# An LSTM over 16 segments on eight cores: fine steps fed back as fp16 differences, and a shorter first sweep

**Profiler page.** The page is one execution under the profiler, slowest core; times in us unless marked ns, Lnnn a source line. Parts: engine busy times, 40 slices in busy tenths (PEclk is TensorE's granted clock), DMA queues, the critical chain, the costliest instruction groups (busy, mean ns, idle before and its releaser), DMA issues.

```text
span 172.0 us, 6622 instructions; the slowest of 8 cores (168.2 to 172.0 us)
## 1 busy us (share of the span) xinstructions
PE 152.5 (89%) x2572; PEld 126.4 (74%) x2574; DVE 121.5 (71%) x617; ACT 95.0 (55%) x428; POOL 28.8 (17%) x70
## 2 busy tenths in 40 slices
PE   6189969899999999999999999999999999999980
PEld 2035536567787777899889898898888988889870
DVE  1159579998998877779676766767667676666765
ACT  3020958777778767565465454654546546364550
POOL 1154140000000000010110101101132232322222
PEclk9999999999999999999999999999999999999998
DMA  3897000000000000000000000000000010100110
GB/s 71 197 247 236 17 6 4 0 4 0 4 0 2 4 0 6 0 4 6 0 4 4 0 6 4 0 4 6 4 2 4 4 61 4 63 4 4 61 50 15
DMA packets 2486, 4.76 MB, mean 28 GB/s; under 512 B 528, under 2 KB 1040, under 8 KB 2448
## 3 DMA queue, kind: packets, MB, share of 16 engines
q1 hardware_dynamic: 2448, 4.27, 9.2%
HBM read 3.22 MB, written 1.05 MB: 25 GB/s over the span
## 4 chain that ended last, share of the span: by engine, by line
PE 52%; DVE 33%; issue 7%; ACT 7%; DVEq 0%
PE psum L566 25%; PE psum L495 16%; DVE prod L710 8%; DVE c L716 8%; DVE prod L705 7%; PE psum L488 6%; ACT sig_if L426 6%; DVE h_hi L683 4%; PE psum L558 3%; DVE xw_coarse L657 2%; ACT tanh_c L435 1%; PE psum L519 1%; DVE xw_lo L678 1%; DVE x_lo L662 1%; DVE h_lo L692 1%
## 5 line engine op out<-in xcount | busy, mean ns | idle before, releaser
L566 PE MATMUL psum<-h_hi,wh_hi 128*128 128x64 f16 x880 | 56.2, 193 | 7.0 <-DVE h_hi L683 6.9
L426 ACT ACTIVATE sig_if<-psum 128x128 f32<-128x128 f32 x110 | 30.9, 281 | 42.4 <-PE psum L566 42.1
L566 PEld LDWEIGHTS psum<-h_hi,wh_hi 128*128 128x128 f16 x880 | 41.1, 97 | 12.7 <-DVE h_hi L683 12.5
L566 PE MATMUL psum<-h_hi,wh_lo 128*128 128x64 f16 x576 | 46.4, 192 | 0.0
L705 DVE TENSOR_TENSOR prod<-sig_if,c 128x64 f32<-128x64 f32 x110 | 24.7, 224 | 26.3 <-ACT sig_if L426 26.2
L566 PE MATMUL psum<-h_lo,wh_hi 128*128 128x64 f16 x576 | 36.4, 194 | 0.1
L435 ACT ACTIVATE tanh_c<-c 128x64 f32<-128x64 f32 x110 | 26.1, 254 | 16.0 <-DVE c L716 7.8
L346 POOL TENSOR_TENSOR h_f<-sig_o,tanh_c 128x64 f32<-128x64 f32 x37 | 13.3, 360 | 116.3 <-ACT tanh_c L435 116.3
L566 PEld LDWEIGHTS psum<-h_hi,wh_lo 128*128 128x128 f16 x576 | 31.5, 97 | 0.0
L558 PE MATMUL psum<-xw_hi,eye_scaled 128*128 128x192 f32 (+1 forms) x108 | 29.8, 309 | 0.0
L683 DVE SCALAR_TENSOR_TENSOR h_hi<-sig_o,tanh_c 128x64 f16<-128x64 f32 x108 | 22.9, 226 | 9.5 <-ACT tanh_c L435 9.5
(11 more groups left out here) (80 smaller groups left out, 167.0 us busy)
## 6 DMA issues: line engine op xcount, KB each, us to landing
wx_raw<-Wx SPq DMA_DIRECT2D x2, 512.0 KB, 8.1
x_sb<-x SPq DMA_DIRECT2D x2, 512.0 KB, 8.7
wh_raw<-Wh SPq DMA_DIRECT2D x4, 256.0 KB, 8.7
y<-y_sb SPq DMA_DIRECT2D x3, 256.0 KB, 2.5
y<-y_sb SPq DMA_DIRECT2D x1, 128.0 KB, 2.2
y<-y_sb SPq DMA_DIRECT2D x2, 64.0 KB, 1.7
eye_sb<-eye SPq DMA_DIRECT2D x1, 64.0 KB, 7.7
bias_sb<-bias SPq DMA_DIRECT2D x1, 4.0 KB, 8.1
```

The costliest lines, as they stand in the source:

```text
L426: nc.scalar.activation(sig_if[:, m].rearrange("p f c -> p (f c)"), gate_psum(m)[:, 0:2 * COLS], ACT.Sigmoid, scale=unscale).then_inc(s_sig ...
L566: done = nc.tensor.matmul(gate_psum(bank)[:, at * COLS:(at + 1) * COLS], weights[:, k, r], state[:, k, start:start + COLS], start=False, s ...
```

**Old kernel.**

- median of three runs: 173.55 us
- profiled execution, its own time: 173.8 us
- span of the profile (slowest core): 172.0 us
- TensorE (PE) busy: 152.5 us, 89%
- VectorE (DVE) busy: 121.5 us, 71%
- ScalarE (ACT) busy: 95.0 us, 55%
- GpSimd (POOL) busy: 28.8 us, 17%
- first matmul with h (t = 1): at 23.68 us
- first fine step (t = 20): at 71.14 us
- last verdict copied: at 170.35 us

**Computes.**

```python
xW = jnp.einsum('ntd,dg->ntg', x, Wx) + b          # x: 32 x 256 x 256, Wx: 256 x 1024

def step(carry, xw_t):
    prev_h, prev_c = carry
    a = xw_t + prev_h @ Wh                         # Wh: 256 x 1024
    i = sigmoid(a[:, :H]); f = sigmoid(a[:, H:2*H])
    o = sigmoid(a[:, 2*H:3*H]); g = tanh(a[:, 3*H:])
    next_c = f * prev_c + i * g
    next_h = o * jnp.tanh(next_c)
    return (next_h, next_c), next_h

_, hs = jax.lax.scan(step, (h0, 0), xW over time)  # 256 steps
y = x + hs
```

**Patch.** The plan begins the first sweep at place 11 instead of 8. The gates of places 8 to 11 are computed without h, and c is carried over those four places on VectorE before the first step with h; 53 steps remain, of which 16 are coarse (t = 1 to 16) and 36 fine (t = 17 to 52). Of the fine ones the first five are direct: h rounded to fp16 times wh_hi and wh_lo, 32 matmuls. The other 31 are delta steps. For each place an fp16 `h_hat` of the sweep before is kept; its product with both parts of Wh (32 matmuls) goes into the gate bank along with the injection, ahead of the step, and the step itself multiplies only `delta`, the fp16 difference of the new h from h_hat, by wh_hi (16 matmuls). From sweep 3 on the steps alternate between two sets of three gate banks. The whole h_f32 is now made by VectorE alone; ScalarE renews h_hat in sweep 3; the largest delta is part of the final comparison. The products of the projection are spread over t = 1 to 18, and the copies of the first coarse projections are ordered anew.

```diff
+AHEAD = 3
+PLAN = [(HALF + AHEAD, SEG_LEN), (0, 3 * SEG_LEN // 4), (0, 0), (0, 0)]
...
+COARSE_STEP, DIRECT_STEP, DELTA_STEP, GENERAL_STEP = range(4)
+DIRECT_STEPS = 5
...
+    steps = []
+    for at, (n, place) in enumerate(flat):
+        kind = GENERAL_STEP if general else COARSE_STEP if place < plan[n][1] else DELTA_STEP
+        if kind == DELTA_STEP and any(before.coarse for before in steps[-DIRECT_STEPS:]):
+            kind = DIRECT_STEP
+        steps.append(Step(t0 + at, sweep0 + n, place, kind, place == plan[n][0] and sweep0 + n > 0, n == len(plan) - 1))
     for step, after in zip(steps, steps[1:]):
-        step.fine = step.fine or not after.coarse
+        step.fresh = after.kind in (COARSE_STEP, DIRECT_STEP)
...
+ALL_FULL = next(s.t for s in MAIN if not s.coarse and s.place < HALF)
+for s in MAIN[ALL_FULL:]:
+    s.bank_set = (s.t - ALL_FULL) % 2
...
-WLO_AT = 4
+WLO_AT = 5
...
-STEP_PRODUCTS = [0,0]+[4]*4+[7]*9+[6]*5+[3]
+STEP_PRODUCTS = [0, 6, 4, 6, 0] + [8] * 4 + [7] * 8 + [4] * 2
...
-COPIES = {"act": [(0, WHOLE), (1, WHOLE), (4, FEW), (2, WHOLE), (5, FEW), (7, FEW), (6, REST_OF_HALF), (5, REST_OF_HALF), (3, REST_OF_HALF)],
-          "dve": [(3, FEW), (6, FEW), (7, REST_OF_HALF), (4, REST_OF_HALF)]}
+COPIES = {"act": [(0, WHOLE), (1, WHOLE), (2, WHOLE), (4, REST_OF_HALF), (5, REST_OF_HALF), (4, FEW), (5, FEW)],
+          "dve": [(3, WHOLE), (6, WHOLE), (7, WHOLE)]}
...
+            def renew(s):
+
+                for m in range(BLOCKS):
+                    act.wait_ge(s_h[m], s.h_count)
+                nc.scalar.activation(h_hat[:, s.place, :, ROWS:ROWS + COLS], h_f32[s.sweep % 2][:, s.place], ACT.Copy,
+                                     scale=H_SCALE).then_inc(s_hat, 1)
...
+                    if t > 1 and t <= len(MAIN) and MAIN[t - 1].hat_count:
+                        renew(MAIN[t - 1])
...
+            for m in range(BLOCKS):
+                first_gate(first_if[:, m, 0], R_IFG[m][0], ACT.Sigmoid)
+                first_gate(first_if[:, m, 1, 1:], R_IFG[m][1], ACT.Sigmoid, first=1).then_inc(s_sig_if[m], 1)
+                first_gate(first_g[:, m], R_IFG[m][2], ACT.Tanh).then_inc(s_tanh_g[m], 1)
+            for m in range(BLOCKS):
+                done = first_gate(sig_o[:, m:m + 1], R_O[m], ACT.Sigmoid, first=AHEAD)
+            done.then_inc(s_sig_o, 1)
             cut_coarse(0, WHOLE)
-            first_gate(tanh_g[:, 0], R_IFG[0][2], ACT.Tanh).then_inc(s_tanh_g[0], 1)
             cut_coarse(1, WHOLE)
-            first_gate(sig_if[:, 1, 0], R_IFG[1][0], ACT.Sigmoid).then_inc(s_sig_if[1], 1)
-            first_gate(tanh_g[:, 1], R_IFG[1][2], ACT.Tanh).then_inc(s_tanh_g[1], 1)
...
-            cut_coarse(4, FEW)
             cut_coarse(2, WHOLE)
...
                     full_copied(pe, FULL_FROM[s.t])
+                if s.kind == DELTA_STEP and MAIN[s.t - 1].hat_needed:
+                    pe.wait_ge(s_hat, MAIN[s.t - 1].hat_needed)
+                last_user = s.t - 2 if ALL_FULL + 2 <= s.t < len(MAIN) else s.t - 1
                 for bank, regions in enumerate((*R_IFG, R_O)):
...
-                    pe.wait_ge(s_sig_o if regions is R_O else s_tanh_g[bank], s.t)
+                    if s.t != ALL_FULL + 1:
+                        pe.wait_ge(s_sig_o if regions is R_O else s_tanh_g[bank], last_user + 1)
...
                                          part[:, s.place, regions[0]:regions[-1] + 1].rearrange("p r c -> p (r c)"),
                                          start=(n == 0), stop=False, skip_group_check=True)
+                    if s.kind == DELTA_STEP:
+                        for k in range(BLOCKS):
+                            for weights in (wh_hi, wh_lo):
+                                gates(s, bank, k, weights, h_hat[:, (s.place - 1) % SEG_LEN])
...
+
+                if s.kind == DELTA_STEP:
+                    return gates(s, bank, k, wh_hi, delta[:, (s.place - 1) % SEG_LEN])
+                done = gates(s, bank, k, wh_hi, h_hat[:, (s.place - 1) % SEG_LEN])
+                return done if s.coarse else gates(s, bank, k, wh_lo, h_hat[:, (s.place - 1) % SEG_LEN])
+
+            def run(steps):
+
+                for s in steps:
+                    t = s.t
+                    pe.wait_ge(s_hi[0], t)
+                    recur(s, IFG0, 0)
+                    recur(s, IFG1, 0)
+                    pe.wait_ge(s_hi[1], t)
+                    recur(s, IFG0, 1).then_inc(s_ifg[0], 1)
+                    recur(s, IFG1, 1).then_inc(s_ifg[1], 1)
+                    recur(s, O, 0)
+                    recur(s, O, 1).then_inc(s_o, 1)
+                    if t == 1:
+                        pe.wait_ge(s_tanh_g[0], t + 1)
+                        keep_warm(BRIDGE[0])
+                    for tile, kind, k in products_of(t):
+                        project(tile, kind, k)
+                    if s is not MAIN[-1]:
+                        inject(MAIN[t + 1])
+
...
                                                xw_hi[:, places(half), r].bitcast(F32), ALU.add, ALU.subtract).then_inc(s_xwlo, 1)
 
 
+            def full_h(s, m):
+
+                dve.wait_ge(s_tanh_c[m], s.t + 1)
+                nc.vector.tensor_tensor(h_f32[s.sweep % 2][:, s.place, m], sig_o[:, m], tanh_c[:, m], ALU.mult).then_inc(s_h[m], 1)
+
+            def fresh_h(s, m):
+
+                dve.wait_ge(s_tanh_c[m], s.t + 1)
+                nc.vector.scalar_tensor_tensor(own(h_hat[:, s.place], m), sig_o[:, m], H_SCALE, tanh_c[:, m],
+                                               ALU.mult, ALU.mult).then_inc(s_hi[m], 1)
+
+            def delta_h(s, m):
+
+                dve.wait_ge(s_h[m], s.h_count)
+                nc.vector.scalar_tensor_tensor(own(delta[:, s.place], m), h_f32[s.sweep % 2][:, s.place, m], H_SCALE,
+                                               own(h_hat[:, s.place], m), ALU.mult, ALU.subtract).then_inc(s_hi[m], 1)
+
+            def largest_delta(s):
...
-                        next_c(0)
-                        enter(1)
+                    enter(1)
+                    next_c(0)
                     next_c(1)
                     if s is MAIN[-1]:
                         break
-                    dve.wait_ge(s_tanh_c[0], t + 1)
-                    high_h(s, 0)
-                    dve.wait_ge(s_tanh_c[1], t + 1)
-                    high_h(s, 1)
-                    if s.fine:
+                    if s.kind == GENERAL_STEP:
+                        high_h(s, 0)
+                        high_h(s, 1)
+                        full_h(s, 0)
                         full_h(s, 1)
-                    if s.fine:
                         low_h(s, 0)
-                    if s.fine:
                         low_h(s, 1)
-                    if t == 1:
-                        copy_coarse(7, REST_OF_HALF)
-                        dve.wait_ge(s_x[0], 16)
-                        nc.vector.tensor_copy(x_hi[:, 0, places(0)], x_sb[:, places(0), 0]).then_inc(s_xhi[0][0], 1)
-                    if t == 2:
-                        copy_coarse(4, REST_OF_HALF)
+                        continue
+                    if s.fresh:
+                        fresh_h(s, 0)
+                        fresh_h(s, 1)
+                    else:
+                        full_h(s, 0)
+                        full_h(s, 1)
+                        if s.hat_needed:
...
+                nc.vector.tensor_tensor(first_prod[:, m], first_if[:, m, 0], first_g[:, m], ALU.mult).then_inc(s_first, 1)
+
+            def first_place(place):
+
+                before = first_prod[:, :, 0] if place == 1 else first_c[:, :]
+                dve.wait_ge(s_first, 2 * place)
+                nc.vector.tensor_tensor(first_kept[:, :], first_if[:, :, 1, place], before, ALU.mult).then_inc(s_first, 1)
+                dve.wait_ge(s_first, 2 * place + 1)
+                if place < AHEAD:
+                    nc.vector.tensor_tensor(first_c[:, :], first_kept[:, :], first_prod[:, :, place], ALU.add).then_inc(s_first, 1)
+                else:
+                    for m in range(BLOCKS):
+                        nc.vector.tensor_tensor(own(c, m), first_kept[:, m], first_prod[:, m, place], ALU.add).then_inc(s_c[m], 1)
...
-            dve.wait_ge(s_zero, 3)
-            first_c(0)
+            dve.wait_ge(s_zero, 5)
+            first_entering(0)
+            first_entering(1)
+            for place in range(1, AHEAD + 1):
+                first_place(place)
             largest(1, 1)
...
-            copy_coarse(3, FEW)
+            copy_coarse(3, WHOLE)
+            dve.wait_ge(s_sig_o, 1)
+            copy_coarse(6, WHOLE)
```

More of the change, by code:

```diff
@@ L56, with __init__ @@
 TOLERANCE = 2.0 ** -19
-PLAN = [(HALF, SEG_LEN), (0, 3 * SEG_LEN // 4), (0, 0), (0, 0)]
+DELTA_LIMIT = 2.0 ** -10 * H_SCALE
+DELTA_CHUNK = 4
+DELTA_CHUNKS = SEG_LEN // DELTA_CHUNK
+AHEAD = 3
+PLAN = [(HALF + AHEAD, SEG_LEN), (0, 3 * SEG_LEN // 4), (0, 0), (0, 0)]
 GENERAL = [(0, 0)] * SEGMENTS
+COARSE_STEP, DIRECT_STEP, DELTA_STEP, GENERAL_STEP = range(4)
+DIRECT_STEPS = 5
 class Step:
```

(153 more changed lines are left out.)

62 lines of the change are left out of this document (29 added, 33 removed).

**Estimate beforehand.** The prediction took a chain of dependent steps as the bound, with TensorE's work nearly level in delta steps. From 173.55 us, fine steps -4.2, coarse steps -4.4, start-up +3.9 and comparison +0.3 gave 169.1 us, range 165.5 to 172.6.

**Effect.** Change in run time: +2.7%.

The changed kernel takes 178.17 us (median of four runs, 178.0 to 178.5) against 173.56 us before: a ratio of 1.0268, 95% interval 1.0247 to 1.029. It is 4.6 us slower, where 4.5 us less were forecast. The profiled execution took 178.28 us, with a span of 176.5 us on its slowest core (core 5).

A forecast was written before the change was run, and what follows sets the result against it.

The forecast's parts named there:

- the delta steps: Fine steps after the direct ones: chain of 2.46 us, nearly level with TensorE's work, taken as 2.53 us, 78.4 for 31.
- The way to the other side: TensorE bounds fine steps at 2.7 us, start-up loss stays: kernel 174.5 us; chance of slower by over 0.3%: 0.08.
- the 16 coarse steps at 43.1 us: First sweep: the 16 remaining steps carry nearly all the same products, 43.1 us against 47.5 for 19, 4.4 less.
- The direct steps at 14.2 us: First five fine steps: two with four products at 3.2 us and a last at 2.9 us, adding 14.2 us.
- The start-up loss of 3.9 us: Before the first step with h: last maximum of Wh moves from 18.75 to about 22.4, copies add a little; 3.9 us lost.
- The longer comparison at 0.3 us: At the kernel's end: the longer final comparison adds 0.3 us.

**Why the prediction was wrong.**

**What was right: the delta steps.** The forecast was that the chain of a delta step would be 2.46 us, with 16 matmuls ahead of the sigmoids and one more VectorE operation behind the tanh, and that TensorE's unchanged work might round it up to 2.53 us. It took 2.45 us, and 2.50 in the last sweep, against 2.66 before, so 30 of them took 74.3 us where 2.53 us each gives 75.9. With the new fine steps alone, on the old plan of 56 steps, the kernel took 165.2 us instead of 173.6 (ratio 0.9518). The way to the other side that the prediction named, delta steps of 2.7 us, did not happen.

**The main cause: the shortened first sweep starves TensorE.** Beginning the first sweep at place 11 instead of 8 takes three coarse steps away. It also takes away the time in which VectorE could prepare what TensorE reads next, and puts the c of four places ahead of the last maximum of Wh, for which the first step with h has to wait. The kernel with both parts of the change took 178.2 us, that with the fine steps only 165.2: this part costs 13.0 us (by the ratios), and more than eats the 8.4 us that the other brings. Between these two kernels the start-up is 5.7 us longer, the coarse steps 3.7 and the direct ones 3.3 (means of the eight cores). The part includes the new spread of the products and order of the copies, and not all of its cost is bound to the shorter sweep: with two of VectorE's preparations one step earlier, and nothing else changed, 6.0 us came back and 7.0 remained.

**The step that failed most: the 16 coarse steps at 43.1 us.** The prediction summed them from the products that each carries on TensorE and from the 2.16 us of the chain. They took 50.9 us on the slowest core, longer than the 19 before (47.8). The sum left out that a step can wait for a preparation:

- At t = 4 TensorE stood still for 3.04 us, until VectorE had copied two tiles (1.40 us) behind that step's h. The coarse tiles are finished in t = 3, and the second sweep, which reads them, now opens at t = 5 and not at t = 8.
- At t = 12 it waited 2.34 us for the eighth piece of wh_lo, which VectorE makes behind h of the same step, since the pieces start at t = 5 instead of 4 and the products that need them come at t = 12 instead of 13.
- The steps behind these waits ran partly at half clock: t = 5 to 6 took 4.05 us instead of 2.64.

The distances from t = 4 to 6 and from t = 12 to 14 were 8.09 and 9.72 us. Without a wait and at full clock I estimate 4.8 and 5.5 from undisturbed steps of the profiles (2.16 us for a step that waits only for its chain, 2.62 for t = 5 at full clock, 2.75 for t = 13 at full clock, taken twice). The excess is 7.5 us and nearly the whole miss of this term.

**The direct steps at 14.2 us** were mis-sized for the same reason. They took 16.3 us on the slowest core: the last full projection is finished in t = 18 and copied behind h of t = 20, and TensorE waited 2.17 us for it before it could inject t = 21; the next step then took 4.04 us instead of 2.47. With the last products finished a step earlier, and so the copy in time, the five took 12.69 us.

**The start-up loss of 3.9 us** had its mechanism right, the c of four places ahead of the last maximum of Wh, but was 5.4 us on the slowest core and 5.7 on the mean of the eight. The maximum began 4.15 us later, at 22.90 instead of the forecast 22.4. The larger miss is behind it: the forecast left about 0.25 us for copies, and from the maximum to the first matmul with h it took 6.20 us, before 4.93. Two whole tile copies of 1.39 us stand where one of 0.46 stood, and a third of 0.74 us lies behind h: h was ready at 27.95 us, and the injection waited until 28.87. The eight bridging matmuls ran at half clock, 3.46 us instead of 1.90, but ended at 28.27, before that copy did, so on the slowest core they did not set the start. With the maximum taken first and two copies moved to ScalarE, the first step came 2.2 us earlier on the mean of the cores and the kernel took 174.1 us.

**The longer comparison at 0.3 us** did not show: the last step and the comparison together took 5.39 us, before 5.57.

**How much is waiting and how much is clock.** Making two of the three late preparations earlier gave 172.3 us, 6.0 us less by the ratios, although the two waits sum to 4.5 us. Leaving all waits and filling them with dummy matmuls gave 173.5 us, 5.2 us less, with a granted clock of 1.00 on all eight cores from the first step with h to the last step. The two gains overlap and can't be added. The slowest cores allow a split: the three pairs of steps (the one with the wait and the next) took 8.09, 9.72 and 8.02 us in the changed kernel, 25.8 in all, and 6.50, 8.25 and 6.45 with the waits filled, 21.2 in all; undisturbed they would take about 15.2 us (the estimates above, and 4.90 measured for the last pair where its copy was in time). So of some 10.7 us about 6.0 are waiting and 4.6 are clock, a little under half. Three fewer coarse steps brought nothing even at full clock: with the waits filled, and so still there, t = 1 to t = 17 took 47.84 us, and t = 1 to t = 20 had taken the same before.

**Not tried:** the wait of t = 4 was not removed by itself. Its copies follow products of the step before, so it would take another order of the tiles or products; what that would bring is not shown.

**What to carry to other kernels.**

When steps are taken out of a dependent chain, list what other engines prepare during those steps and by which step each is read; a sum of one engine's work per step hides a preparation that is done one place too late. Before a wait of two or three microseconds is accepted, count also the half-clock matmuls behind it, and look whether filling the wait is cheaper than removing it. And judge two parts of a change separately: here one part alone was worth 4.8%, and the other turned that into a loss of 2.7%.

**What the runs showed of the hardware.**

The same wait did not have the same price on all cores. Around the 2.17 us wait at t = 20 this step and the next together took 6.45 us on three cores and 8.02 us on five, in one execution of one program; at t = 12, with a wait of 2.3 us, six cores paid and two did not (their next step took 2.75 us). Waits view and windows of core 0 and core 5 show the first case, each window from just before the end of the wait; the first pair of lines is core 0, the second core 5:

```profile
PE psum L615 <- DVE xw_lo L754: 2.2, 1, 2.2
...
88.40:93.20 4.80, 4.71 (x107) 4.72 (x108) 2.06 (x14) 2.06 (x12) 0.00 (x0) 1.00 0.01 3
```

```profile
PE psum L615 <- DVE xw_lo L754: 2.2, 1, 2.2
...
91.20:96.00 4.80, 4.72 (x71) 4.67 (x72) 1.56 (x10) 1.25 (x7) 0.00 (x0) 0.67 0.00 0
```

Core 0 waited as long and kept a clock of 1.00. Core 5 had busy matmuls at a mean clock of 0.67, which lies between the two levels of 0.50 (1.2 GHz) and 1.00 (2.4 GHz): the clock was low for part of the stretch. Since the kernel's time is that of its slowest core, a wait that lowers the clock on only some cores is paid in full when one of them is the last.

The Trainium skill, in "TensorE: Matmul & The Clock Gate", Part 1 on the HAM clock gate, says that the default state of the clock is the slow one, 1.2 GHz, and that activity releases it to 2.4 GHz. The traces agree: with the waits left idle the mean clock behind them fell to 0.60 to 0.66 on core 5, and with the same waits filled by dummy matmuls it was 1.00 in every window taken.

A small thing remains open. Delta steps took 2.45 us in the third sweep and 2.50 us in the fourth, in all the kernels that have them. In the fourth, GpSimd adds x to h and no h_hat is renewed; no run separated the two.
